# A graph layer with a mixture of experts: a ring of 64 gathered tiles over both weight matrices, weights loaded by expert at the end

**Profiler page.** One profiled execution on the slowest core, in us unless ns is written; L12 is line 12 of the kernel. 1 busy time (PEld: TensorE's weight loads), 2 busy tenths in 40 slices (PEclk: granted clock), 3 DMA queues, 4 the chain that ended last, 5 costly groups with the idle time before them and its releaser, 6 DMA issues.

```text
span 3347.3 us, 52988 instructions
## 1 busy us (share of the span) xinstructions
PE 2428.1 (73%) x10342; PEld 1962.2 (59%) x10343; DVE 1093.2 (33%) x4069; ACT 674.5 (20%) x1717; POOL 1868.1 (56%) x2002
## 2 busy tenths in 40 slices
PE   4467687777777777777667777777777777777785
PEld 2246565565665566566456666566565556666664
DVE  6653333333333333333233333343333330000000
ACT  4421111111111111111111111111111112222221
POOL 0236566656666566666556666666666614555554
PEclk6788888888888888888888888888888889988988
DMA  6133233333333333333233333333333322222222
GB/s 193 38 126 91 86 95 91 89 89 91 91 94 91 88 96 92 91 93 92 82 89 93 92 90 94 92 92 92 91 94 91 91 91 45 48 45 46 47 47 42
DMA packets 147251, 285.51 MB, mean 85 GB/s; under 512 B 33642, under 2 KB 90012, under 8 KB 147100
## 3 DMA queue, kind: packets, MB, share of 16 engines
q0 software_dynamic: 97824, 238.37, 26.8%
q10 hardware_dynamic: 29492, 30.76, 2.8%
q1 hardware_dynamic: 19912, 16.12, 1.6%
HBM read 253.11 MB, written 33.09 MB: 86 GB/s over the span
## 4 chain that ended last, share of the span: by engine, by line
PE 25%; another core or an unknown queue 19%; issue 17%; DVEq 8%; DMA 7%; DVE 7%; SPq 5%; POOL 4%; POOLq 2%; ACT 1%; ACTq 0%
PE psum L573 17%; DMA out_rows<-coef,sidx 7%; PE psum L592 6%; DVE S L1063 4%; SPq L351 3%; DVEq L291 3%; DVEq L1063 2%; POOL coef L445 2%; DVEq L1054 2%; POOL gidx L439 1%; POOLq L434 1%; PE psum L584 1%; SPq L353 1%; SPq L349 1%
## 5 line engine op out<-in xcount | busy, mean ns | idle before, releaser
L407 POOL DMA_INDIRECT ffn_w<-h_scratch,idx x1612 | 1549.4, 961 | 1014.4 <-SPq L353 481.0
L573 PE MATMUL psum<-ffn_w,S 128*128 x4704 | 1341.9, 444 | 540.1 <-SPq L349 264.8
L573 PEld LDWEIGHTS psum<-ffn_w,S 128*128 128x128 f32 x4704 | 1019.7, 224 | 777.1 <-issue 613.0
L1063 DVE SCALAR_TENSOR_TENSOR S<-nodes,dstT,coef 128x128 f32 (+1 forms) x2352 | 669.5, 347 | 650.4 <-issue 473.1
L754 ACT ACTIVATE blk<-psum 128x256 f32<-128x256 f32 x392 | 150.0, 383 | 1674.5 <-remote 887.9
L592 PE MATMUL psum<-bases_sb,aggT 128*128 128x256 f32 x1568 | 359.2, 388 | 18.2 <-ACT aggT L763 14.5
L592 PEld LDWEIGHTS psum<-bases_sb,aggT 128*128 128x128 f32 x1568 | 305.2, 195 | 65.5 <-ACT aggT L763 17.2
L428 POOL DMA_INDIRECT out_rows<-coef,sidx x104 | 166.1, 1597 | 217.5 <-DMA out_rows<-coef,sidx 153.6
L687 PE MATMUL psum<-ffn_w,coef 128*128 128x256 f32 x832 | 227.7, 436 | 0.0
L763 ACT ACTIVATE aggT<-psum 128x256 f32<-128x256 f32 x392 | 145.1, 370 | 377.3 <-remote 188.9
L1225 DVE TENSOR_TENSOR coef<-psum,coef 128x256 f32<-128x256 f32 x104 | 44.2, 425 | 536.7 <-DMA out_rows<-coef,sidx 354.4
(11 more groups left out here) (170 smaller groups left out, 1107.1 us busy)
## 6 DMA issues: line engine op xcount, KB each, us to landing
ffn_w<-h_scratch,idx POOLq DMA_INDIRECT x1612
ffn_w<-in_L_ffn_W ACTq DMA_DIRECT2D x2, 4096.0 KB
xt<-in_x ACTq DMA_DIRECT2D x48, 128.0 KB
out_rows<-x ACTq DMA_DIRECT2D x48, 128.0 KB
xn_scratch<-xn ACTq DMA_DIRECT2D x48, 128.0 KB
ffn_w<-in_x SPq DMA_DIRECT2D x6, 896.0 KB, 10.5
h_scratch<-ffn_w SPq DMA_DIRECT2D x6, 896.0 KB
bases_sb<-in_L_gnn_bases ACTq DMA_DIRECT2D x1, 2048.0 KB
```

Of the source, the lines that this page charges most:

```text
L407: g.indirect_dma_start(out=ring[:, at:at + D], out_offset=None, in_=h_dram, in_offset=bass.IndirectOffsetOnAxis(ap=idx[:, half, 2 * k + t: ...
L573: mm = t.matmul(acc[jj % 2][:, 0:D], S[:, jj % 2 * STEP + u, :], ring[:, bass.ds((first + u) % (2 * RING) * D, D)], start=False, stop=Fals ...
L1063: op = v.scalar_tensor_tensor(S[:, jj % 2 * STEP + u, :].rearrange("p (b n) -> p b n", n=WIN), window, dstT[:, bass.ds(first + u, 1)], c.t ...
```

**Old kernel.**

- median of 3 runs: 3350.19 us (3345.15 to 3354.59)
- the profiled execution: time, span: 3349.66 us, 3347.3 us
- PE busy: 2428.1 us (73%)
- DVE busy: 1093.2 us (33%)
- ACT busy: 674.5 us (20%)
- GpSimd (POOL) busy: 1868.1 us (56%)
- mean granted TensorE clock: 0.853
- gathers of the ring (L407): 1612, first at 86.0 us, last at 2690.7 us

**Computes.**

```python
# x (6250, 256) f32; src, dst, edge_type (206250,); edge_weight (206250, 1)
def gnn(h, src, dst, rel_type, norm, bases, w_comp):
    weight = jnp.einsum('rb,bio->rio', w_comp, bases)
    xw = jnp.einsum('ni,rio->nro', h, weight)
    msg = xw[src, rel_type] * norm
    return jax.nn.relu(jax.ops.segment_sum(msg, dst, num_segments=h.shape[0]))

def ffn(x, Wg, bg, W1, b1, W2, b2):
    _, idx = jax.lax.top_k(x @ Wg + bg, 2)
    mask = jax.nn.one_hot(idx, 8).sum(axis=-2)
    h = jax.nn.gelu(jnp.einsum('td,edh->teh', x, W1) + b1[None], approximate=False)
    y = jnp.einsum('teh,ehd->ted', h, W2) + b2[None]
    return jnp.einsum('ted,te->td', y, mask)

x = x + gnn(layernorm(x), src, dst, edge_type, edge_weight, bases, w_comp)
x = x + ffn(layernorm(x), Wg, bg, W1, b1, W2, b2)
```

**Change tried.** The ring gets 32 places of a pair (64 tiles) instead of 16 (32 tiles), and lies from the start of the memory that both weight matrices share. The transposed edge weights get memory of their own, so that no gather of the first round waits for the coefficients. The index lists for one half of the double buffer hold 64 tiles instead of 32. Since the ring now covers W1 too, W1 is no longer loaded ahead of the edges: after them, the biases are loaded first and then W1 and W2 expert by expert, each expert with a semaphore of its own that PE waits for.

```diff
--- before.py
+++ after.py
@@ -15,7 +15,7 @@
 
 EPS = 1e-5
 WIN = 16
-RING = 16
+RING = 32
 STEP = 6
 CODE = 2048
 ROUND = 1.5 * (1 << 23)
@@ -115,15 +115,13 @@
         w2_sb = ffn_w[:, NE * DH * H:]
 
         xin = ffn_w[:, 0:NT * D].rearrange("p (t d) -> p t d", d=D)
-        WT0 = NE * DH * H + NE * HC * D - NCOL * P
-        wT = ffn_w[:, WT0:]
+        wT = sb("wT", [P, NCOL * P])
         types_raw = ffn_w[:, NT * D:NT * D + NCOL * P].bitcast(I32)
-        assert NT * D + NCOL * P <= WT0
-
-        RING0 = NE * DH * H
-        ring = ffn_w[:, RING0:RING0 + RING * 2 * D]
-        EARLY = (WT0 - RING0) // (2 * D)
-        assert RING0 + RING * 2 * D <= NE * DH * H + NE * HC * D
+        assert NT * D + NCOL * P <= NE * (DH * H + HC * D)
+
+
+        ring = ffn_w[:, 0:RING * 2 * D]
+        assert RING * 2 * D <= NE * (DH * H + HC * D)
 
         coef = sb("coef", [P, (NTILE + STEP) * B])
         RAW = NCOL * P
@@ -248,7 +246,7 @@
         oh_used = sem("oh_used")
         sums_ok = sem("sums_ok")
         coef_ok = sem("coef_ok")
-        w_in, b_in = sem("w_in"), sem("b_in")
+        w_in, b_in = [sem(f"w_in{e}") for e in range(NE)], sem("b_in")
         idx_ok = sem("idx_ok")
         ring_in = [sem(f"ring_in{k}") for k in range(RING)]
         gathered = sem("gathered")
@@ -394,11 +392,9 @@
 
                 wait_apart(pool, idx_ok, copies + 1, (h_out, HOUT))
                 for k in range(n):
-                    if first and k == EARLY:
-                        pool.wait_ge(coef_ok, COEFS)
                     if not first:
                         wait_apart(pool, released, m0 + (k - RING + 1), (h_out, HOUT))
-                    if k == RING - 1:
+                    if k == RING - 1 and after:
 
 
                         indices(1 - half, m0 + RING, after)
@@ -410,14 +406,15 @@
                         ).then_inc(ring_in[k], 16)
 
             rest = NPAIR - turns * 2 * RING
-            assert 0 < rest <= RING
+            assert RING < rest <= 2 * RING
             indices(0, 0, RING)
             gathers(0, 0, RING, 0, RING, first=True)
             gathers(1, RING, RING, 1, RING)
             with pool.Fori(1, turns) as turn:
                 gathers(0, turn * 2 * RING, RING, turn * 2, RING)
                 gathers(1, turn * 2 * RING + RING, RING, turn * 2 + 1, RING)
-            gathers(0, turns * 2 * RING, rest, turns * 2, 0)
+            gathers(0, turns * 2 * RING, RING, turns * 2, rest - RING)
+            gathers(1, turns * 2 * RING + RING, rest - RING, turns * 2 + 1, 0)
 
 
             pool.wait_ge(slots_ok, 1)
@@ -658,7 +655,6 @@
             pe.wait_ge(b_in, 32)
             t.transpose(ps_y[1][:, 0:NE * HC], b1_rows[0:NE * HC, :], ident[0:NE * HC, 0:NE * HC]).then_inc(b1_ps, 1)
             pe.wait_ge(slots_ok, 1)
-            pe.wait_ge(w_in, 32)
 
             def rows_T(k):
                 for h in range(2):
@@ -694,6 +690,7 @@
             start = 0
             for e in range(NE):
                 end = last_group(pe, e)
+                pe.wait_ge(w_in[e], 32)
                 with pe.Fori(start, end) as k:
                     up(k, e)
                     rows_T(k + 1)
@@ -742,8 +739,6 @@
                 a.activation(acc[n][:, 0:D], zeros[:, :], ACT.Copy).then_inc(acc_zero, 1)
             act_.dma_start(bases_sb[:, :, :, :].rearrange("p b h o -> p (b h) o"),
                            bases.rearrange("b (h p) o -> p (b h) o", p=P)).then_inc(bases_in, 16)
-            act_.dma_start(w1_sb.rearrange("p (k n) -> p k n", n=H),
-                           W1.rearrange("e (h p) n -> p (e h) n", p=P)).then_inc(w_in, 16)
             act_.wait_ge(tables, 6)
 
             def block_out(j, jj, end):
@@ -806,12 +801,17 @@
 
 
             act_.wait_ge(acc_zero, NBLK + 2)
-            act_.dma_start(w2_sb.rearrange("p (k n) -> p k n", n=D),
-                           W2.rearrange("e (c p) n -> p (e c) n", p=P)).then_inc(w_in, 16)
-
             act_.dma_start(b1_rows[0:NE * HC, :], b1.rearrange("e (c n) -> (e c) n", n=P)).then_inc(b_in, 16)
             act_.dma_start(b2_bc, b2.rearrange("(o e) n -> o (e n)", o=1).to_broadcast([P, NE * D])
                            ).then_inc(b_in, 16)
+            w1_of = w1_sb.rearrange("p (e h n) -> p e h n", h=DH, n=H)
+            w2_of = w2_sb.rearrange("p (e c n) -> p e c n", c=HC, n=D)
+            for e in range(NE):
+                act_.dma_start(w1_of[:, e, :, :], W1[e, :, :].rearrange("(h p) n -> p h n", p=P)
+                               ).then_inc(w_in[e], 16)
+                act_.dma_start(w2_of[:, e, :, :], W2[e, :, :].rearrange("(c p) n -> p c n", p=P)
+                               ).then_inc(w_in[e], 16)
+
             act_.wait_ge(b1_ps, 1)
             a.activation(b1T, ps_y[1][:, 0:NE * HC], ACT.Copy).then_inc(b1_ok, 1)
             act_.wait_ge(b1_ok, 1)
```

**After the run.** Run time went up by 1.9%.

The changed kernel took 3420.88 us (median of 10), the kernel before beside it 3357.35 us: ratio 1.0194, 95% interval 1.015 to 1.0238. It is slower by about 65 us by this ratio (63.5 us by the medians). That is clear of 1; whether it reaches 2% the interval leaves open.

The account below looks back on a forecast made before the run. The prediction took GpSimd's gathers to feed TensorE through a mostly full ring, with GpSimd not alone in setting the pace. It summed 38 - 18 - 10 = +10 us to 3360 us, range 3270 to 3400 us.

Parts of the forecast that it names:

- The ring isn't short of places, so depth brings nothing to the steady stretch: Steady edge stretch: the ring was full 231 times in 392 blocks, so more places should bring next to nothing.
- The rival to this: Edge stage: a deeper ring bridges 5 us stalls, saving a quarter of 481 us: about 3240 us; chance of faster 0.29.
- Early gathers cost 77% of their length: +38 us: Coefficient stage: forty more gathers at 1.26 us are 50 us, 77% of a stretch with gathers lost, about 38 us.
- 18 us come back, since the steady stretch has 40 gathers fewer: Steady edge stretch: 40 gathers fewer to issue; GpSimd only partly sets the pace, so 18 of 50 us return.
- 10 us come back, since W1 no longer loads from 206 to 240 us: Stretch of 206 to 240 us: W1's 4 MB leave DMA engines that were 80% busy, estimated to save 10 us.
- The late loads cost nothing: End of kernel: 8 MB instead of 4 MB load by expert, the first in a few us, costing nothing.

**Why the prediction was wrong.**

The prediction was 3360 us, 10 us more than before: 38 us lost to the extra early gathers, 18 and 10 us given back later. Slower was its likeliest outcome, and the kernel did become slower; but what should have come back didn't.

The main cause of the 65 us: the deeper ring has 32 tiles more to fill ahead, and the change lets 40 more gathers (64 for 24) run in one unbroken stream during the coefficient stage. While GpSimd gives out gathers without a pause, PE, DVE and ACT practically stand still. So those gathers cost their full length, 50 us (40 at 1.25 us), and hardly anything of it came back. The coefficients ended at 253.8 us instead of 203.5. What shows it: the same kernel with the same 64 early gathers, but given out in pairs with pauses of 1.2 to 2.5 us between most of them, ended the coefficients at 187.5 us, and its ratio to the kernel before was 0.9945 instead of 1.0194. With plain loads of as many bytes from SyncE's queue in place of those gathers it was 0.9856.

Point by point:

- **The ring isn't short of places, so depth brings nothing to the steady stretch.** Right in that it brought nothing; whether it costs a little there, isn't shown. GpSimd waited for a place 239 times after 231. From the 16th block to the last the kernels that ran 32 pairs ahead took 2438 to 2481 us, those with 16 pairs 2425 to 2457 us. The rival to this, that a deeper ring would bridge stalls and save a quarter of the 481 us of waits, isn't seen either: the waits rose to 596.3 us. (By its own numbers its time is 3230 us, not 3240; and 1612 gathers at 1.266 us are 2,040 us, not 2,030. Neither changes the forecast.)
- **Early gathers cost 77% of their length: +38 us.** The direction was right, the size too small: +50.4 us, all of their length. The 77% came from a single distance of two reductions, 15.7 us against 3.6, and not from the stage. With no early gather at all the coefficients ended at 176.2 us, with 24 at 202.5 us: 26.3 us for 30 us of gathers, or 88%. The longer the stream, the nearer to a standstill: in the changed kernel two reductions stood 49.0 us apart.
- **18 us come back, since the steady stretch has 40 gathers fewer.** This is the step that failed. The edge stage, from the last coefficient to the last transformation, took 7.2 us more than before and not 18 us less. With plain loads for the first 64 tiles it had 40 gathers fewer in it than with a ring of 16 places on the same chip, and took 2564 us to that kernel's 2559 us. Where the ring is full, gathers run in short bursts set by the released places, and 40 gathers fewer saved nothing. A fill isn't an advance on later work, as it had been booked.
- **10 us come back, since W1 no longer loads from 206 to 240 us.** Not seen, and the second part of the step that failed: DVE had built the matrices of the eighth block 30 us after its first one in both kernels, although the DMA engines had been 80% busy while W1 was loaded. With 16 places and W1 loaded late it was 28.5 us, so in that stretch at most 1.4 us came back.
- **The late loads cost nothing.** The profiled execution has +5.1 us from the last transformation to the end; PE began on the first gathered rows of an expert 6.0 us after the gather had started, before 2.9 us. It didn't wait for weights: all were in by 2823.3 us, the first expert's by 2802.9 us, and PE first needed them at 2818.7 us. In the whole time it can't be told from nothing: all of the change but the depth and the 40 early gathers gave 0.9996 (0.9967 to 1.0025).

So the sum should have been 50 - 0 - 0 + 5, with about 7 us more in the edge stage. One trace of each kernel can't tell these 7 us from the scatter (the kernel before alone took 3332 to 3369 us). A part of them may be GpSimd standing 3.5 us or more, four times in the changed kernel and never before, where its instructions were fetched from memory; that stays open.

One could think that holding the extra gathers back until the coefficients are done mends it. It doesn't: with 24 early gathers the ratio was 1.0139, with none 1.0154. The stream then stopped the first blocks instead (the eighth block of edges was built 80 and 108 us after the first instead of 30). When GpSimd ran only 16 pairs ahead in the ring of 32 places the ratio was 0.9997, so neither the place of the ring nor the late loads cost anything that can be measured.

What a standstill looks like, in the timeline of the changed kernel (PE, ACT and DVE; GpSimd's gathers go on every 1.25 us):

```profile
104.84 0.87 DVE L990 TENSOR_SCALAR bases_sb<-aggT,partf 128x512 bf16<-128x512 bf16 x3
...
107.29 0.52 PE L518 MATMUL psum<-comp_parts,bases_sb 128*128 128x96 bf16 x4
107.61 0.63 PE L514 MATMUL psum<-bases_sb 128*128 x1
114.40 0.60 ACT L725 ACTIVATE aggT<-psum 128x512 bf16<-128x512 f32 x1 [10.60 <-remote]
115.03 0.35 DVE L990 TENSOR_SCALAR bases_sb<-aggT,partf 128x512 bf16<-128x512 bf16 x1 [8.72 <-issue]
127.70 0.60 ACT L725 ACTIVATE aggT<-psum 128x512 bf16<-128x512 f32 x1 [12.70 <-remote]
141.00 0.60 ACT L725 ACTIVATE aggT<-psum 128x512 bf16<-128x512 f32 x1 [12.70 <-remote]
152.21 1.76 DVE L997 TENSOR_REDUCE aggT<-psum 128x512 f32<-128x1536 f32 x1 [36.83 <-remote]
154.03 0.50 PE L518 MATMUL psum<-comp_parts,bases_sb 128*128 128x96 bf16 x4 [45.79 <-issue]
```

DVE's operations don't run longer than otherwise (the reduction takes 1.76 us, as without gathers). It's the time between them. ACT's copies wait for PE and DVE only; PE's last matmul ended at 108.2 us and DVE's last comparison at 115.4 us, and yet ACT went on at 127.70 and again at 141.00 us, 13.3 us apart. What had been done took 12 us and more to be noticed.

The trace records the arrival of signals, too, and there the delay lies with PE's. DVE's reduction waits for the four groups of matmuls of line 518 that end, by the trace, from 105.5 to 107.8 us; their signals arrive at 111.6, 125.6, 138.2 and 152.2 us, and the reduction starts 0.02 us after the last. The signals of PE's line 514, which ACT waits for, arrive one by one at 114.4, 127.7 and 141.0 us. ACT's own signal isn't late in the same stream: ACT ended at 115.00 and DVE went on at 115.03. When the stream is over, PE's signals come together, in the kernel before six of them from 119.96 to 120.18 us, 3.6 us behind the last early gather, in the changed one six at 174 us, 9 us behind it. So ACT and DVE stand because they wait for PE. Why PE's completions are held while GpSimd gives out gathers stays open; the ends of matmuls in a trace are modelled, so it can't be told whether the matmul or only its signal is late.

The Trainium skill (SBUF — State Buffer, section SBUF: two separate sides) tells of a lock between VectorE and GpSimd: a VectorE operation in one of its two-port modes keeps GpSimd from writing descriptors. That isn't what is seen here: the gathers kept their step of 1.25 us, and the ones that stood were the others, ACT and PE among them. The same section of the Trainium skill advises to issue such a DMA from ACT's or SP's queue, for the sake of the DMA. Here plain loads from SyncE's queue spared the engines: their coefficients ended at 175.4 us.

**What to carry to other kernels.**

Before deepening a buffer, ask whether its filler already waits for places; if it does, expect nothing from the depth in the steady stretch, and a price for the filling. Book early work at what it does to the stage in which it lands, by a stretch where it runs without a break, and don't book a saving later unless that later stretch is bound by it. A prefetch by GpSimd's gathers should be paced by the progress of the stage that it runs under: pauses of 1.2 to 2.5 us between pairs turned 1.0194 into 0.9945.

**What the runs showed of the hardware.**

- GpSimd's stream of indirect gathers, one every 1.25 us, nearly stops PE, DVE and ACT, with the DMA engines only 36% busy. 8 MB of plain loads from SyncE's queue don't (DVE busy for 83.11 of 92 us), nor do the same gathers in pairs with pauses of 1.2 to 2.5 us (84.62 of 96 us).
- In that stream PE's signals arrive about 13 us apart (those of one line at 111.6, 125.6, 138.2 and 152.2 us), the last 44 us after its matmul by the trace; a signal from ACT to DVE took 0.03 us.
- In the stream of the changed kernel the granted clock was 0.52, nearly the 1.2 GHz level, after PE had fallen idle (6.87 us busy in 71); behind it, at 0.89 over 84 us, PE was busy for 44.10 us. The clock doesn't explain the standstill: from 108.2 to 154.0 us no matmul runs at all.
- A loop body of GpSimd can be fetched again from memory while it runs (queue q14 carried 68 packets of instructions, before 14), and GpSimd then stood for 3.66 us between two gathers. Twice as long a loop doesn't do it alone: with plain loads first, or with 16 pairs ahead, the same loop had 18 packets and no such gap. The run with pauses had 68 packets and six such gaps and was still faster than the kernel before (0.9945), so the cost is small beside the fill; how large it is isn't shown.
